# The look-up of a gated expert layer: one f32 matmul a step becomes three bf16 matmuls over a table of three-part tokens

**Profile.** One profiled execution on the slowest core, in us unless ns is written; L12 is line 12 of the kernel. 1 busy time (PEld: TensorE's weight loads), 2 busy tenths in 40 slices (PEclk: granted clock), 3 DMA queues, 4 the chain that ended last, 5 costly groups with the idle time before them and its releaser, 6 DMA issues.

```text
span 2660.1 us, 48026 instructions
## 1 busy us (share of the span) xinstructions
PE 2264.7 (85%) x11466; PEld 1232.5 (46%) x11466; DVE 2488.9 (94%) x13377; ACT 1703.8 (64%) x3995; POOL 1773.8 (67%) x2142
## 2 busy tenths in 40 slices
PE   4478998888889889898988988989899888897886
PEld 3345544444454454454544544445445443353444
DVE  3699799999999999999999999999999999999960
ACT  2243776767676667577675767667666666666664
POOL 1133878677677676677766777768677676676766
PEclk8587999999998989899898999899989898889877
DMA  2211222222222222122221222222122122221220
GB/s 61 54 31 39 52 53 59 49 55 51 46 59 53 51 53 52 49 53 52 52 52 44 58 45 55 56 49 62 45 54 50 40 58 52 52 53 45 49 49 16
DMA packets 124750, 133.67 MB, mean 50 GB/s; under 512 B 39931, under 2 KB 112598, under 8 KB 124462
## 3 DMA queue, kind: packets, MB, share of 16 engines
q1 hardware_dynamic: 122996, 127.82, 20.6%
q0 software_dynamic: 928, 1.72, 0.2%
q10 hardware_dynamic: 546, 1.06, 0.1%
HBM read 102.77 MB, written 27.87 MB: 49 GB/s over the span
## 4 chain that ended last, share of the span: by engine, by line
DVE 84%; PE 7%; DMA 3%; issue 2%; ACT 2%; POOL 1%; SPq 1%; ACTq 0%; POOLq 0%; DVEq 0%
DVE idx L624 30%; DVE keys L626 28%; DVE vals L620 24%; PE ps L1154 1%; PE ps L1227 1%; DMA looked_s<-in_mask_in 1%; DMA digit_d<-dcode 1%; DVE nmax L580 1%; SPq L465 1%; PE ps L1204 1%; DMA rows<-digit_d 1%; DVE ntop L596 1%; PE ps L1207 1%; DVE digits L601 0%; PE ps L1078 0%
## 5 line engine op out<-in xcount | busy, mean ns | idle before, releaser
L995 POOL TENSOR_TENSOR picked<-looked_s,code 128x384 f32<-128x384 f32 (+1 forms) x912 | 896.1, 991 | 479.0 <-ACT looked_s L753 477.2
L624 DVE FIND_INDEX8 idx<-vals,keys 128x8 uint16<-128x192 f32 x2712 | 939.8, 347 | 0.0
L753 ACT ACTIVATE looked_s<-ps 128x384 f32<-128x384 f32 (+1 forms) x912 | 447.8, 491 | 630.2 <-PE ps L1154 628.1
L620 DVE MAX8 vals<-keys 128x8 f32<-128x192 f32 x2712 | 820.3, 342 | 30.7 <-ACT keys L712 30.7
L626 DVE MATCH_REPLACE8 keys<-vals,keys 128x192 f32<-128x192 f32 x2486 | 839.9, 338 | 0.0
L1154 PE MATMUL ps<-code,table 128*128 128x384 f32 (+1 forms) x1824 | 832.5, 540 | 0.0
L745 ACT ACTIVATE code<-ps 128x768 f32<-128x768 f32 (+1 forms) x912 | 738.0, 809 | 59.2 <-PE ps L1144 52.0
L1144 PE MATMUL ps<-rows,codew 17*128 17x384 bf16 (+1 forms) x1824 | 317.8, 345 | 217.0 <-ACT code L745 155.5
L1144 PEld LDWEIGHTS ps<-rows,codew 17*128 17x128 bf16 x1824 | 86.6, 91 | 767.8 <-ACT code L745 416.4
L1154 PEld LDWEIGHTS ps<-code,table 128*128 128x128 f32 x1824 | 309.4, 202 | 201.1 <-issue 166.1
L1207 PE MATMUL ps<-xwt,wexp 96*96 96x128 f32 x1792 | 270.4, 298 | 37.4 <-ACT xwt L719 32.9
(11 more groups left out here) (145 smaller groups left out, 2212.1 us busy)
## 6 DMA issues: line engine op xcount, KB each, us to landing
wexp<-in_w_exp SPq DMA_DIRECT2D x58, 576.0 KB, 4.4
wdown<-in_w_down SPq DMA_DIRECT2D x58, 576.0 KB, 4.4
digit_d<-dcode SPq DMA_DIRECT2D x56, 384.0 KB, 2.6
rows<-digit_d SPq DMA_DIRECT2D x224, 96.0 KB
table<-norm_d SPq DMA_DIRECT2D x448, 3.0 KB
patch<-in_patches SPq DMA_DIRECT2D x16, 108.0 KB, 4.9
tok_d<-h SPq DMA_DIRECT2D x16, 84.8 KB
norm_d<-hs SPq DMA_DIRECT2D x16, 84.8 KB
```

What stands on the lines that cost most here:

```text
L620: nc.vector.max(vals[:, par, e, at], from_keys[:, e, :]).then_inc(chain, 1)
L624: found = nc.vector.max_index(idx[:, par, e, at], vals[:, par, e, at], from_keys[:, e, :])
L753: nc.scalar.activation(looked_s[:, o % 4, 0:w], ps[:, LOOK_B[o % 2], 0:w], ACT.Copy).then_inc(looked_out, 1)
L995: nc.gpsimd.tensor_tensor(picked[:, o % PICKS, w], looked_s[:, o % 4, w], code[:, o % 4, 1, w], ALU.mult).then_inc(picked_ready, 1)
```

**Timings so far.**

- median of 3 runs: 2670.26 us (2662.3 to 2677.62)
- profiled execution, its own time: 2661.93 us
- its span: 2660.1 us
- granted TensorE clock, mean: 0.906
- busy: PE, DVE, ACT, POOL: 2264.7, 2488.9, 1703.8, 1773.8 us
- look-up on PE (L1154), 1824 records: 832.5 us, mean 540 ns
- product on POOL (L995), 912: 896.1 us, mean 991 ns
- code out of PSUM on ACT (L745), 912: 738.0 us, mean 809 ns

**Computes.**

```python
y = _moe_mlp(hidden_states, sg_w, su_w, sd_w)
for i in range(E):
    gate_feature = hidden_states * pe[i] @ gate_w + gate_b
    gate_weight, gate_idx = jax.lax.top_k(gate_feature, K)      # 96 of 192, in order
    gate_weight = jax.nn.softmax(gate_weight, axis=-1)
    gathered = jnp.take_along_axis(hidden_states, gate_idx, axis=-1)
    y = y + _moe_mlp(gathered * gate_weight, eg_w[i], eu_w[i], ed_w[i])
```

**Change tried.**

`norm_d`, `rest_d` and the table hold each normed feature as three bf16 values whose sum is the f32 feature, side by side. Once an image, GpSimd splits the normed tokens (`split_image`: round to bf16, subtract, round the remainder, subtract). The store of `norm_d` waits for the split. The codes are bf16. A look-up is three bf16 matmuls accumulated in PSUM, each with every third element of the table as its weights.

```diff
@@ -32,6 +32,7 @@
 OCT = 16
 PER = TILE // OCT
 LO, HI = 16, D // 16
+SPLIT = 3 * LO
 TILES = TOKENS // TILE
 REST = TOKENS - TILES * TILE
 
@@ -246,9 +247,9 @@
 def build(nc, patches, txt, w_patch, b_patch, w_qk, scale, w_v, w_o, pos_t, w_pos, w_gate, b_gate, w_shared,
           w_sdown, w_exp, w_down, w_m1, w_m2, cols, ident_in, place_in, code_in, mask_in, out):
     tok_d = nc.dram_tensor("tok_d", [TOKENS, D], F32, kind="Internal").ap()
-    norm_d = nc.dram_tensor("norm_d", [TOKENS, D], F32, kind="Internal").ap()
+    norm_d = nc.dram_tensor("norm_d", [TOKENS, HI * SPLIT], BF16, kind="Internal").ap()
     normt_d = nc.dram_tensor("normt_d", [HALF, 2, TOKENS], F32, kind="Internal").ap()
-    rest_d = nc.dram_tensor("rest_d", [TILE, D], F32, kind="Internal").ap()
+    rest_d = nc.dram_tensor("rest_d", [TILE, HI * SPLIT], BF16, kind="Internal").ap()
     digit_d = nc.dram_tensor("digit_d", [2, 2, 2, TILE, COLS], BF16, kind="Internal").ap()
 
     with ExitStack() as ctx:
@@ -267,7 +268,7 @@
         gatew = sb("gatew", [HALF + 1, 2, D])
         pe_col = sb("pe_col", [HALF, 2, EXPERTS])
         rows = sb("rows", [128, OCT, COLS], BF16)
-        table = sb("table", [128, OCT, TILE])
+        table = sb("table", [128, OCT, PER, LO, 3], BF16)
         wm1 = sb("wm1", [HALF, 2, D])
         wm2 = sb("wm2", [HALF + 1, 2, D])
         colv = sb("colv", [HALF, 8])
@@ -298,6 +299,8 @@
         ot = sb("ot", [128, 2, TOK])
         h2 = sb("h2", [TOK, D])
         hs = sb("hs", [TOK, D])
+        hparts = sb("hparts", [TOK, HI, LO, 3], BF16)
+        hrest = sb("hrest", [TOK, D])
         hst = sb("hst", [HALF, 2, TOK])
         stat = sb("stat", [TOK, 2, 4])
         nmax = sb("nmax", [TOK, HEADS])
@@ -310,7 +313,7 @@
         digits = sb("digits", [TILE, 2, COLS], U16)
         dcode = sb("dcode", [TILE, 2, 2, COLS], BF16)
         codew = sb("codew", [128, 128], BF16)
-        code = sb("code", [TILE, 4, 2, COLS])
+        code = sb("code", [TILE, 4, 2, COLS], BF16)
         ntop = sb("ntop", [TILE, 2, GRP])
         esum = sb("esum", [TILE, 2, GRP])
         einv = sb("einv", [TILE, 2, GRP])
@@ -363,6 +366,7 @@
                                                              sem("att_norm"))
         att_max, att_exp, att_rinv, att_o = sem("att_max"), sem("att_exp"), sem("att_rinv"), sem("att_o")
         tok_out, norm_out, normt_out = sem("tok_out"), sem("norm_out"), sem("normt_out")
+        rounded, split = sem("rounded"), sem("split")
 
         nt_gate_in, nt_mlp_in, resid_in, nt_rest_in, rest_out = (sem("nt_gate_in"), sem("nt_mlp_in"), sem("resid_in"),
                                                                  sem("nt_rest_in"), sem("rest_out"))
@@ -419,7 +423,8 @@
                     at = slice(i * TOK, (i + 1) * TOK)
                     sp.wait_ge(att_norm, LN[i, "proj"])
                     sp.dma_start(tok_d[at, :], h2[:]).then_inc(tok_out, 16)
-                    sp.dma_start(norm_d[at, :], hs[:]).then_inc(norm_out, 16)
+                    sp.wait_ge(split, i + 1)
+                    sp.dma_start(norm_d[at, :], hparts[:].rearrange("p a l s -> p (a l s)")).then_inc(norm_out, 16)
                     if i == 0:
                         first = norm_d[0:REST, :]
                         sp.wait_ge(norm_out, 16)
@@ -459,10 +464,10 @@
                     else:
                         sp.wait_ge(rest_out, 16)
                         src = rest_d
-                    src = src.rearrange("(q r j) (hi lo) -> r j hi q lo", q=QUADS, j=PER, lo=LO)
+                    src = src.rearrange("(q r j) (hi x) -> r j hi q x", q=QUADS, j=PER, x=SPLIT)
                     for r in range(2 * part, 2 * part + 2):
                         for j in range(PER):
-                            sp.dma_start(table[HI * j:HI * (j + 1), QUADS * r:QUADS * (r + 1), LO * j:LO * (j + 1)],
+                            sp.dma_start(table[HI * j:HI * (j + 1), QUADS * r:QUADS * (r + 1), j].rearrange("p o l s -> p o (l s)"),
                                          src[r, j]).then_inc(table_in[part], 16)
 
                 def slot(t, g):
@@ -695,7 +700,7 @@
                         k = 0 if stage == "embed" else 1
                         act.wait_ge(att_mean, LN[i, stage])
                         if k and i:
-                            act.wait_ge(norm_out, 16 * i)
+                            act.wait_ge(split, i)
                         nc.scalar.activation((hs if k else xn)[:], h2[:] if k else h[:, i % 2, :], ACT.Square, bias=stat[:, k, 1:2],
                                              accum_out=stat[:, k, 2:3]).then_inc(att_square, 1)
                     if stage[0] == "s":
@@ -920,6 +925,22 @@
                         nc.gpsimd.tensor_scalar((hs if k else xn)[:], h2[:] if k else h[:, i % 2, :], stat[:, k, 1:2], stat[:, k, 3:4],
                                                 ALU.add, ALU.mult).then_inc(att_norm, 1)
 
+                def split_image(i):
+
+                    whole, left = hs[:].rearrange("p (a l) -> p a l", l=LO), hrest[:].rearrange("p (a l) -> p a l", l=LO)
+                    pool.wait_ge(att_norm, LN[i, "proj"])
+                    if i:
+                        pool.wait_ge(norm_out, 16 * i)
+                    if i == 1:
+                        pool.wait_ge(rest_out, 16)
+                    nc.gpsimd.tensor_copy(hparts[:, :, :, 0], whole).then_inc(rounded, 1)
+                    pool.wait_ge(rounded, 3 * i + 1)
+                    nc.gpsimd.tensor_tensor(left, whole, hparts[:, :, :, 0], ALU.subtract).then_inc(rounded, 1)
+                    pool.wait_ge(rounded, 3 * i + 2)
+                    nc.gpsimd.tensor_copy(hparts[:, :, :, 1], left).then_inc(rounded, 1)
+                    pool.wait_ge(rounded, 3 * i + 3)
+                    nc.gpsimd.tensor_tensor(hparts[:, :, :, 2], left, hparts[:, :, :, 1], ALU.subtract).then_inc(split, 1)
+
                 def hide(tm, u, e):
                     width = REST if tm == 0 and e is None else TILE
                     before = units_before(tm) + u
@@ -982,6 +1003,8 @@
                         attend(*OUT_STAGE[step])
                     for pair in MORE_STAGE.get(step, ()):
                         attend_more(*pair)
+                        if pair[1] == "proj":
+                            split_image(pair[0])
                     if step in FINAL_POOL_AT:
                         final(*FINAL_POOL_AT[step])
 
@@ -1032,6 +1055,8 @@
                     attend_more(i, stage)
                     if (i, stage) == (0, "turn_h"):
                         pack()
+                    if stage == "turn_h":
+                        split_image(i)
                 square(0)
                 slots(slot)
                 for step in range(AFTER, AFTER + 2 * OCT + 2):
@@ -1151,7 +1176,9 @@
                     pe.wait_ge(code_ready, OCT * n + o + 1)
                     if n or o >= 2:
                         pe.wait_ge(looked_out, OCT * n + o - 1)
-                    ins = nc.tensor.matmul(ps[:, LOOK_B[o % 2], w], table[:, o, :], code[:, o % 4, 0, w], start=True, stop=True)
+                    for s in range(3):
+                        ins = nc.tensor.matmul(ps[:, LOOK_B[o % 2], w], table[:, o, :, :, s].rearrange("p j l -> p (j l)"), code[:, o % 4, 0, w],
+                                               start=(s == 0), stop=(s == 2))
                     ins.then_inc(looked, 1)
 
                 def put(n, r):
```

**Estimate beforehand.** VectorE was taken to bound the kernel, with 84% of the chain of waits. Start +5, look-ups -7, split +3 and tail -4 made -3 us, from 2670.3 to about 2667 us; 2654 to 2680 us 8 times in 10.

**After the run.** The edit cost 0.58% of the run time.

The changed kernel took 2686.69 us, median of 5 runs (2682.52 to 2687.63), against 2670.26 us of 5 runs before: a ratio of 1.0058 (95% interval 1.004 to 1.0076). In a later comparison the same two kernels gave 1.0022 (1.001 to 1.0035; 2678.66 us, 8 runs, against 2672.36 us, 17 runs). So the change is slower, by 0.2 to 0.6%; weighted by their runs the two ratios make 1.0036, some 10 us. The two intervals do not touch, though the kernels are the same: between comparisons a ratio can move by 0.36%. Ratios leave out runs more than 1.5% above the fastest of their kernel, which are three of the six with a code matmul done twice and none elsewhere. The profiled execution after took 2687.53 us, 25.6 us more than the profiled one before (2661.93 us); these two lie at opposite ends of their ranges, so their traces show more of a difference than the medians.

The account below looks back on a forecast made before the run.

Parts of the forecast that it names:

- VectorE bounds the kernel, its sort reads no table, and its pace does not depend on GpSimd: Sorting chain on VectorE, 84% of the waits: reads keys only; a pair's round takes 1.83 us with GpSimd idle or busy.
- So the steady part cannot move: Steady loop: roughly 900 cheaper look-ups buy nothing; only the start, the long wait near 300 us and the tail can move.
- A look-up falls from 0.81 to about 0.5 us, at the low clock from 1.58 to 1.0: Look-up on TensorE: three bf16 matmuls at 0.17 us each take about 0.5 us, 0.3 us less at full clock.
- The start gets 5 us longer: Before the loop: larger table memset adds 1 to 3.5 us, split of image 1 adds 2 to 3, together about 5.
- Cheaper look-ups make up 7 us by 303 us, the split of image 2 takes 3, so the long wait for keys ends 1 us later: From 140 to 303 us: a third off 20 us of look-ups, -7; GpSimd's split near 284 us, +3; wait ends 1 us later.
- The end gets 4 us shorter: Tail after the last sort, from 2573 us: look-ups give -3 us, a shorter GpSimd product about -1.
- The way to a slower end: GpSimd falls behind, and keys come late in every image: Loop: strided, mixed-type GpSimd work delays keys about 1.5 us for each of 16 images; 2700 us; slower given 0.12.

**Why the prediction was wrong.**

It said 2667 us (2654 to 2680) and most likely no measurable change; the kernel came to 2686.69 us, and to 2678.66 us when timed again.

**Main cause.** TensorE, with less to do in the look-up, was granted a lower clock, 0.853 against 0.898 in the mean of the runs; with the first of the three look-up matmuls done a second time for nothing it was 0.900 again. At the lower clock VectorE, in the three small operations with which it closes a block of its sort, more often found GpSimd at work and waited for it: for over 0.3 us in 17 to 20 of 57 blocks in four traces at a mean clock of 0.858 or less, in 10 to 12 in three at 0.894 or more. These operations took 57 to 65 us in all in the first group and 50 to 51 us in the second. That is the loss in the steady part, 13.7 us in the first trace of the changed kernel and 5.7 us in the second.

That these waits make up the difference in the steady part is shown: with the three operations taken away in both kernels (a TENSOR_REDUCE in place of one, the other two left out) the sort, from the long wait for keys to its end, took 2237.9 us in either. That the clock is what brings them is argued from the seven traces; the extra matmul could also help by its place in the step. A run with an extra matmul elsewhere, 2765.48 us at a clock of 0.829, did not raise the clock and so does not settle it.

The second part of the loss lies ahead of the steady part: VectorE's one long wait for its keys, near 300 us, ended 14.2 and 11.5 us later in the two traces. The later start, by 4.8 us, is likely one reason, though with the start undone alone (the table's memset off the path, the transposed store ahead of the split tokens) this wait still ended at 318.86 us, and the ratio to the kernel before was 1.0029 (1.0002 to 1.0056), not clearly better than the changed kernel's 1.0022 and 1.0058. With the start undone and the extra look-up matmul together it was 0.9978 (0.9961 to 0.9995), under the kernel before, at a clock of 0.901. With the extra matmul alone it was 1.0018 (0.9998 to 1.0038). So the start is worth 10.7 us beside the extra matmul, and the extra matmul 13.6 us beside the undone start; these two figures come from different comparisons, between which the ratio of one unedited kernel moved by 0.36%, some 10 us, so their sizes are uncertain.

**VectorE bounds the kernel, its sort reads no table, and its pace does not depend on GpSimd.** Right for the sort: less the three small operations that close a block it took 2217.6 to 2219.1 us, from the long wait to its end, in seven traces of these kernels and their variants, and the chain that ended last stayed 84% VectorE.

**So the steady part cannot move.** This is the step that failed. It judged VectorE by MAX8, FIND_INDEX8 and MATCH_REPLACE8 and left out the three TENSOR_SCALAR operations a block, 51.3 us of busy time before. These do depend on GpSimd: one lasted 2.54 us instead of 0.25 while GpSimd ran three operations without a gap, and their sum rose to 65.0 us in one trace of the changed kernel and 57.0 us in the other. Without them the sort from that long wait on was the same 2237.9 us in both kernels. The trace of before already had such waits: 51.3 us where 57 closings at the medians of 0.155, 0.247 and 0.247 us are 37 us.

**A look-up falls from 0.81 to about 0.5 us, at the low clock from 1.58 to 1.0.** Too low: it took 0.65 us at full clock, so that 0.16 us were saved and not 0.3, and 1.07 to 1.16 us at the low one. That the clock itself would fall was not thought of: the same matmuls of five other lines took 74.3 us more, against 161.7 us saved.

**The start gets 5 us longer.** Right in the sum: memset +3.4 us, first matmul +4.3, transposed store +3.3, first store of digits +4.8. The Trainium skill has the memset's part on the page "VectorE: DVE Perf Modes" (Zero memsets can be issued as uint32): a memset costs by the element, whatever its type. The trace agrees, 1.76 us for 2048 f32 and 5.18 us for 6144 bf16 elements, 0.86 and 0.84 ns each.

**Cheaper look-ups make up 7 us by 303 us, the split of image 2 takes 3, so the long wait for keys ends 1 us later.** This step failed too, in size: the wait ended 14.2 us later in the first trace of the changed kernel and 11.5 us later in the second. The 7 us did not show: a look-up saved half of what was reckoned, and the clock from 100 to 350 us was 0.75 and 0.76 instead of 0.82. How much of the delay is the change's own stays open, as the kernel before, with nothing but its closings edited, ended this wait at 316.05 us at a clock of 0.75, 12.3 us later than in its own trace. The split's part is seen in these two stretches of the timeline of the changed kernel, GpSimd and then TensorE:

```profile
294.45 0.50 POOL L936 CAST hparts<-hs 113x192 bf16<-113x192 f32 x1
...
296.24 0.60 POOL L942 TENSOR_TENSOR hparts<-hrest,hparts 113x192 bf16<-113x192 f32 x1
296.79 2.65 POOL L1018 TENSOR_TENSOR picked<-looked_s,code 128x384 f32<-128x384 f32 x3
```

```profile
295.58 0.65 PE L1180 MATMUL ps<-code,table 128*128 128x384 bf16 x3
298.66 0.34 PE L1169 MATMUL ps<-rows,codew 17*128 17x384 bf16 x2 [2.42 <-ACT code L750]
300.27 0.61 PE L1093 MATMUL ps<-ident,hs 113*96 113x113 f32 x2 [1.28 <-ACT st L840]
300.68 1.16 PE L1180 MATMUL ps<-code,table 128*128 128x384 bf16 x3
```

The split holds GpSimd from 294.45 to 296.84 us, the products behind it come late, TensorE stands idle for 2.42 and again for 1.28 us, and where the look-up before it took 0.65 us the next one, at 300.68 us, takes 1.16 us. The granted clock was 1.00 from 288 to 298.6 us and 0.50 from 300.2 to 304 us, that is 2.4 and then 1.2 GHz (it had been 0.50 from 276 to 284 us too); in the kernel before it was 1.00 all the way from 276 to 304 us. The Trainium skill's page "TensorE: Matmul & The Clock Gate" (The HAM clock gate) has it that the slow clock is the default and activity releases the fast one. The trace agrees in its two levels and durations. But the length of the split does not decide it: with the splits of images 2 to 15 cut to their first operation the clock fell to 0.50 in this stretch as well (304 to 308 us), and the long wait ended at 319.05 us.

**The end gets 4 us shorter.** 2.7 us in the first pair of traces; over seven traces of the two kernels and their variants it runs from 83.9 to 87.6 us, and over two of the changed kernel itself from 84.0 to 87.6 us, so one pair neither bears this step out nor refutes it.

**The way to a slower end: GpSimd falls behind, and keys come late in every image.** Not this way. GpSimd got less busy (1773.8 to 1731.0 us: products at 905 instead of 991 ns, against 35 us of splits), keys came late no more often, and with the splits in the loop cut to a quarter of their operations the kernel took 2681.64 us beside 2678.66 us uncut. So the measured slowness did not come by the way that the prediction had called the strongest.

**What to carry to other kernels.**

Work taken off an engine that is not the bottleneck can lower its granted clock and, as far as these runs show, cost time by it: compare the mean duration of the lines that were not changed before counting what the changed line saved. Look for the small operations of the bounding engine whose duration varies (mean well above the median), since that is where another engine's timing gets into it. A memset at the start that grows with a new layout delays the first matmul when that waits for it (29.66 to 34.00 us here); moving it costs little, but look in a trace whether the gain reaches the end. And time the unedited kernel again before comparing effects of half a per cent: its own ratio moved from 1.0058 to 1.0022 here.

**What the runs showed of the hardware.**

A look-up matmul more a step on TensorE, its result thrown away, raised the mean granted clock from 0.853 to 0.900 in the changed kernel and from 0.850 to 0.901 in the one with the start undone, which took 2663.23 us with it and 2675.36 us without (in two comparisons, ratios 0.9978 and 1.0029). A code matmul more made the changed kernel much slower (2765.48 us) at a clock of 0.829. A TENSOR_SCALAR of 0.25 us on VectorE lasted 2.54 us in one closing while GpSimd ran instructions without a gap, and a TENSOR_REDUCE in the place of such operations stayed at 0.14 to 0.17 us in the mean. With no such operation at the closings, the steady sort of two different kernels agreed to 0.1 us in 2238, at clocks of 0.858 and 0.907.
